# Expert stage of a four-stage transformer kernel: router logits, token counts, row loads, GpSimd queue and statistics rearranged

### Which function is being tuned?

```python
x = x + cross_attention(layernorm(x), ctx, ...)          # stage 3, 16 heads of 128
h = layernorm(x)                                          # stage 4, 4096 tokens of 256
logits = h @ router_w                                     # router_w: 256 x 8
expert_idx = argmax(logits); score = sigmoid(max(logits))
xs = h * score
for e in range(8):
    m = expert_idx == e
    out += where(m, silu(where(m, xs, 0) @ gate_w[e]) * (where(m, xs, 0) @ up_w[e]) @ down_w[e], 0)
shared = silu(h @ shared_gate_w) * (h @ shared_up_w) @ shared_down_w
x = x + out + shared
```

### What does the change do?

The last tile statistics: the aggregation of 28 of the 32 tiles is done by VectorE in the last two tiles of stage 3, and their inverse deviations at its end. Logits: the router weights, padded from 8 to 32 columns with zeros, become the stationary operand in four column tiles, one for each tile of a group; ScalarE copies the result, and one matmul turns it back. Counts: prefix sums over tiles are products with constant 0/1 matrices (`earlier`) in place of VectorE's doubling steps, and the sum over experts is a product with `below` and a reduction. The down product of the last group goes to other banks, after the transposes of the first rows. SyncE issues the first eight row loads ahead of the last two stores to `token_base`. GpSimd runs `drain` after the scatters and three times in the loop, and gathers one tile further ahead. The core of the diff:

```diff
+        EARLY = shared["rstd_ready"] = T - 4
...
+            act.wait_ge(s["mv_done"], EARLY)
+            act.activation(lnv[:, 0:EARLY], mv[:, 0:EARLY, 1], ACT.Ln, bias=eps_col[:, 0:1]).then_inc(s["early_done"], 1)
+            act.wait_ge(s["early_done"], 1)
+            act.activation(rstd[:, 0:EARLY], lnv[:, 0:EARLY], ACT.Exp, scale=-0.5).then_inc(s["early_done"], 1)
+            act.wait_ge(s["early_done"], 2)
...
+            def with_statistics(ch, slot):
+                step(ch, slot)
+                if isinstance(ch.t, int) and ch.t >= T - 2:
+                    n = CHUNKS * (ch.t - T + 2) + ch.c
+                    if n == 0:
+                        dve.wait_ge(s["stat_done"], T - 4)
+                    for t in range(min(CHUNKS * n, EARLY), min(CHUNKS * (n + 1), EARLY)):
+                        dve.bn_aggr(mv[:, t, :], stats[:, t, :]).then_inc(s["mv_done"], 1)
+
+            steps(dve, with_statistics, TAIL)
             dve.wait_ge(s["stat_done"], T)
-            for t in range(T):
+            for t in range(EARLY, T):
...
+            sp.wait_ge(s["router_clear"], 1)
+            sp.dma_start(router[:, :, 0:E1], io["L1_ffn_router_w"].rearrange("(k p) e -> p k e", p=P)).then_inc(s["router_in"], 16)
...
             for g in range(G):
+                if g == G - 2:
+                    all_sent(sp)
+                    for j in range(ROWS):
+                        load_rows(sp, j)
                 sp.wait_ge(s["res_done"], 2 * (g + 1))
                 sp.dma_start(base_view[:, g * GT:(g + 1) * GT, :], x_sb[:, g * GT:(g + 1) * GT, :]).then_inc(s["base_out"], 16)
-            all_sent(sp)
-            for j in range(FIRST_LOADS, NE):
+            for j in range(ROWS, NE):
...
-                for t in range(GT * g, GT * (g + 1)):
-                    for k in range(KD):
-                        mm = pe.matmul(logit[:, t, :], xT[:, k, t * P:(t + 1) * P], router[:, k, :], start=(k == 0), stop=(k == KD - 1))
-                mm.then_inc(s["l_done"], 1)
-
-            transpose_tokens(0)
-            for g in range(1, G):
-                transpose_tokens(g)
-                logits(g - 1)
-            logits(G - 1)
-
-            def gate_up(g):
+                have(pe, s["lT_used"], g - 1)
+                for k in range(KD):
+                    for i in range(GT):
+                        t = GT * g + i
+                        mm = pe.matmul(b_lT[g % 2][i * RP:(i + 1) * RP, 0:P], router[:, k, :], xT[:, k, t * P:(t + 1) * P], start=(k == 0), stop=(k == KD - 1))
+                mm.then_inc(s["lT_done"], 1)
+
+            def turn_logits(g):
+                have(pe, s["lT_used"], g + 1)
+                experts = ident[:, :].rearrange("p (i q) -> p i q", q=RP)[:, :, 0:E1]
+                pe.matmul(logit[:, GT * g:GT * (g + 1), :], lT[:, g % 2, :], experts, start=True, stop=True).then_inc(s["l_done"], 1)
+
+            for g in range(G + 2):
+                if g < G:
+                    transpose_tokens(g)
+                if 1 <= g <= G:
+                    logits(g - 1)
+                if g >= 2:
+                    turn_logits(g - 2)
...
-            def down(g):
+            def down(g, high_low, banks):
...
+            def count_tokens():
+                pe.wait_ge(s["ones_set"], 1)
+                pe.wait_ge(s["route"], CHOSEN)
+                flat = chosen[:, :, :].rearrange("p t e -> p (t e)")
+                for k in range(CK):
+                    mm = pe.matmul(b_c[:, 2 * TE - CK + k:2 * TE - CK + k + 1], flat[:, k * P:(k + 1) * P], ones[:, 0:1], start=True, stop=True)
+                mm.then_inc(s["count_done"], 1)
+
             pe.wait_ge(s["w_split"], 1)
-            gate_up(0)
-            pe.wait_ge(s["c_in"], 16 * 3)
-            pe.wait_ge(s["ones_set"], 1)
-            pe.wait_ge(s["route"], CHOSEN)
-            pe.matmul(b_c[:, 0:T * E1], before_me[:, :], chosen[:, :, :], start=True, stop=True)
-            pe.matmul(b_c[:, T * E1:2 * T * E1], ones[:, :], chosen[:, :, :], start=True, stop=True).then_inc(s["count_done"], 1)
+            gate_up(0, count_tokens)
+            pe.wait_ge(s["c_in"], 16 * 5)
+            pe.wait_ge(s["route"], SCORED + 1)
+            for k in range(CK):
+                pe.matmul(b_c[:, TE:TE + E1], counts[:, k, :], earlier[:, k, TE:TE + E1], start=(k == 0), stop=(k == CK - 1))
+            pe.matmul(b_c[:, 0:TE], before_me[:, :], chosen[:, :, :], start=True, stop=False)
+            for k in range(CK):
+                mm = pe.matmul(b_c[:, 0:TE], counts[:, k, :], earlier[:, k, 0:TE], start=False, stop=(k == CK - 1))
+            mm.then_inc(s["offset_done"], 1)
             with pe.Fori(1, G) as g:
                 gate_up(g)
-                down(g - 1)
-            down(G - 1)
+                have(pe, s["res_done"], 2 * (g - 1))
+                down(g - 1, hg, b_down)
...
+            pe.wait_ge(s["route"], ROUTE)
+            transpose_rows(0)
+            pe.wait_ge(s["silu_done"], KF * G)
+            down(G - 1, xg, b_last)
             pe.wait_ge(shared["experts1_in"], 16 * (2 * KD + KF))
-            pe.wait_ge(s["route"], ROUTE)
-            pe.wait_ge(s["silu_done"], KF * G)
             pe.wait_ge(s["h_done"], KF * G)
-            for j in range(-3, NE + 1):
+            pe.wait_ge(s["res_done"], 2 * (G - 1))
+            for j in range(-2, NE + 1):
...
-            act.preload_act_table_set("natural_log_exp_and_others")
-            norm_scales(act, mv, T, rstd, eps_col, lnv, s["rstd_done"])
+            ready = shared["rstd_ready"]
+            act.activation(lnv[:, ready:T], mv[:, ready:T, 1], ACT.Ln, bias=eps_col[:, 0:1]).then_inc(s["rstd_done"], 1)
+            act.wait_ge(s["rstd_done"], 1)
+            act.activation(rstd[:, ready:T], lnv[:, ready:T], ACT.Exp, scale=-0.5).then_inc(s["rstd_done"], 1)
+
+            def copy_logits(g):
+                have(act, s["lT_done"], g + 1)
+                have(act, s["l_done"], g - 1)
+                act.copy(lT[:, g % 2, :], b_lT[g % 2][:, 0:P]).then_inc(s["lT_used"], 1)
+
             for g in range(G):
                 for k in range(KD):
                     have(act, s["xT_done"], KD * g + k + 1)
                     act.copy(xT[:, k, GTOK * g:GTOK * (g + 1)], b_x[(g % 2) * KD + k][:, :]).then_inc(s["xT_used"], 1)
-                if g == G - 3:
+                if g >= 1:
+                    copy_logits(g - 1)
+                if g == 2:
                     act.wait_ge(s["s_in"], 16 * 3)
                     act.copy(s_w[0][:, :, :], s_raw[:, :, :]).then_inc(s["w_high"], 1)
+            copy_logits(G - 1)
...
-            scaled = (0, 4, 8, 12, 16, 20, 24, 28, 32)
+            scaled = [min(T * g // (G - 1), T) for g in range(G + 1)]
...
-                    have(act, s["down_done"], 2 * g)
-                    act.copy(hg[0][:, f, :], hid[:, f, :]).then_inc(s["h_high"], 1)
+                    have(act, *((s["down_done"], 2 * g) if g < G - 1 else (s["up_done"], KF * G)))
+                    act.copy((hg if g < G - 1 else xg)[0][:, f, :], hid[:, f, :]).then_inc(s["h_high"], 1)
                 if g == 0:
                     act.wait_ge(s["route"], SCORED)
-                scale_tokens(T * g // G, T * (g + 1) // G)
+                scale_tokens(scaled[g], scaled[g + 1])
...
-            dve.memset(ones[:, :], 1.0).then_inc(s["ones_set"], 1)
-            dve.memset(kept[:, :, :], 0.0).then_inc(s["kept_set"], 1)
-            dve.wait_ge(s["rstd_done"], 2)
+            dve.memset(router[:, :, :], 0.0).then_inc(s["router_clear"], 1)
+            ready = shared["rstd_ready"]
             for g in range(G):
                 have(dve, s["xT_done"], KD * (g - 1))
+                if GT * (g + 1) > ready >= GT * g:
+                    dve.wait_ge(s["rstd_done"], 2)
                 for i in range(GT):
                     t = GT * g + i
                     dve.tensor_scalar(xln[:, t % (2 * GT), :], x_sb[:, t, :], mv[:, t, 0:1], rstd[:, t:t + 1], ALU.subtract, ALU.mult).then_inc(s["xln_done"], 1)
-            dve.wait_ge(s["w_high"], 1)
-            dve.tensor_tensor(s_w[1][:, :, :], s_raw[:, :, :], s_w[0][:, :, :].bitcast(F32), ALU.subtract).then_inc(s["w_split"], 1)
+                if g == 0:
+                    dve.memset(ones[:, :], 1.0).then_inc(s["ones_set"], 1)
+                if g == 4:
+                    dve.wait_ge(s["w_high"], 1)
+                    dve.tensor_tensor(s_w[1][:, :, :], s_raw[:, :, :], s_w[0][:, :, :].bitcast(F32), ALU.subtract).then_inc(s["w_split"], 1)
+            dve.memset(kept[:, :, :], 0.0).then_inc(s["kept_set"], 1)
...
+            dve.wait_ge(s["count_done"], 1)
+            did(dve.tensor_copy(counts[:, :, :], b_c[:, 2 * TE - CK:2 * TE].unsqueeze(2).broadcast_to([P, CK, P])))
             hidden(0)
-            dve.wait_ge(s["count_done"], 1)
-            totals = b_c[:, T * E1:2 * T * E1].rearrange("p (t e) -> p t e", e=E1)
-            did(dve.tensor_copy(runs[0][:, :, :], totals))
-            cur, step = 0, 1
```

(156 more changed lines are left out.)

15 lines of the change are left out of this document (5 added, 10 removed).

### Where does the old version spend its time?

One profiled execution on the slowest core, in us unless ns is written; L12 is line 12 of the kernel. 1 busy time (PEld: TensorE's weight loads), 2 busy tenths in 40 slices (PEclk: granted clock), 3 DMA queues, 4 the chain that ended last, 5 costly groups with the idle time before them and its releaser, 6 DMA issues. The chain is left out here.

```text
span 1926.2 us, 48916 instructions
## 1 busy us (share of the span) xinstructions
PE 1729.9 (90%) x17312; PEld 1451.6 (75%) x17312; DVE 1334.4 (69%) x3040; ACT 1179.9 (61%) x2166; POOL 940.5 (49%) x890
## 2 busy tenths in 40 slices
PE   4788888877999998599999999999999999799896
PEld 3666666655888887488888888888888888788564
DVE  5999999966444443587787787777877887455332
ACT  3777777754222322488888888888888887345121
POOL 2666677754000000366666666666666665106564
PEclk9999999978999999799999999999999999779898
DMA  5000000005000000500000000000000000104441
GB/s 160 7 7 5 5 5 5 3 2 179 1 0 0 0 0 2 167 9 14 14 14 14 14 7 14 14 14 14 12 8 14 14 14 7 20 14 138 125 124 58
DMA packets 67332, 59.58 MB, mean 31 GB/s; under 512 B 16347, under 2 KB 63199, under 8 KB 66625
## 3 DMA queue, kind: packets, MB, share of 16 engines
q1 hardware_dynamic: 61840, 45.69, 8.3%
q0 software_dynamic: 5424, 13.01, 2.1%
HBM read 41.85 MB, written 18.65 MB: 31 GB/s over the span
## 5 line engine op out<-in xcount | busy, mean ns | idle before, releaser
L1428 POOL TENSOR_TENSOR c_qk_p<-c_qk,c_zero 128x512 f16<-128x512 f32 x128 | 133.1, 1040 | 266.6 <-PE c_b_t L1214 149.0
L1309 ACT COPY c_qkT<-c_b_t 128x1024 f16<-128x1024 f16 x256 | 255.5, 999 | 0.0
L1358 DVE TENSOR_REDUCE c_ssq<-c_sq 128x4 f32<-128x512 f32 x256 | 173.5, 683 | 84.2 <-ACT c_sq L1292 80.6
L1252 PEld LDWEIGHTS c_b_out<-c_wm,c_pc 128*128 128x128 f32 x1536 | 198.1, 188 | 19.6 <-DVE c_pc L1387 5.8
L1252 PE MATMUL c_b_out<-c_wm,c_pc 128*128 128x256 f32 x1536 | 203.9, 282 | 5.1 <-DVE c_pc L1387 3.3
L1201 PE MATMUL c_b_q<-c_wq,c_xT 128*128 128x512 f32 x768 | 201.9, 399 | 0.0
L1365 DVE SCALAR_TENSOR_TENSOR c_qk<-c_b_k,c_inv,c_gain 128x128 f32<-128x128 f32 x512 | 144.2, 344 | 83.1 <-ACT c_inv L1299 83.1
L1201 PEld LDWEIGHTS c_b_q<-c_wq,c_xT 128*128 128x128 f32 x768 | 146.8, 191 | 34.8
L1243 PE MATMUL c_b_pc<-c_probT,c_ctx_z 128*128 128x128 f32 x1024 | 147.4, 287 | 9.3 <-issue 5.1
L841 ACT ACTIVATE b_sg<-b_gate 128x512 f32<-128x512 f32 x64 | 38.3, 599 | 191.1 <-PE b_gate L779 191.0
L1430 POOL TENSOR_TENSOR c_qk_p<-c_qk,c_qk_p 128x512 f16<-128x512 f32 x128 | 151.1, 1181 | 0.0
(11 more groups left out here) (284 smaller groups left out, 4557.0 us busy)
## 6 DMA issues: line engine op xcount, KB each, us to landing
expert_rows_in<-blank_row SPq DMA_DIRECT2D x39, 128.5 KB, 2.9
d_ring<-expert_rows_in SPq DMA_DIRECT2D x36, 128.5 KB, 2.1
x_sb<-in_x SPq DMA_DIRECT2D x4, 1024.0 KB, 9.0
c_ctx_z<-in_ctx SPq DMA_DIRECT2D x64, 64.0 KB, 2.3
token_base<-x_sb SPq DMA_DIRECT2D x8, 512.0 KB, 3.1
a_ctx<-in_ctx SPq DMA_DIRECT2D x32, 64.0 KB, 1.8
next_weights<-in_L_xattn_Wo SPq DMA_DIRECT2D x1, 2048.0 KB, 8.3
next_weights<-in_L_xattn_Wq SPq DMA_DIRECT2D x1, 2048.0 KB, 12.6
```

The source lines that it names most:

```text
L1252: mm = pe.matmul(b_out[:, 0:D], pc[a][:, h, :], wm[b][:, ch.c * CH + h, :], start=(ch.c == 0 and h == 0 and m == 0), stop=(ch.c == CHUNKS ...
L1309: act.copy(qkT[:, i, :, :, :].rearrange("p a h n -> p (a h n)"), b_t[i][:, :].bitcast(F16)).then_inc(s["t_used"], 1)
L1358: dve.tensor_reduce(ssq[:, i * CH:(i + 1) * CH], sq[:, i, :].rearrange("p (h d) -> p h d", d=HD1), AX.X, ALU.add).then_inc(s["ssq_done"], 1)
L1428: pool.tensor_tensor(high[:, 0], qk[:, 0, :], zero[:, :].broadcast_to([P, CH * HD1]), ALU.add).then_inc(s["q_high"], 1)
```

### What were the times without the change?

| what | us |
|---|---|
| time, median of 3 runs (1928.21 to 1931.89) | 1929.58 |
| the profiled execution: its own time | 1928.03 |
| the profiled execution: span of the trace | 1926.2 |
| expert stage: ScalarE's table load starts | 1659.74 |
| expert stage: first normalisation starts (VectorE) | 1661.66 |
| expert stage: first transpose starts (TensorE) | 1663.09 |
| two `gate_up` of the shared expert one after the other start | 1742.56 and 1751.01 |
| last `gate_up` of the shared expert ends | 1773.54 |
| first matmul of the expert loop starts | 1792.25 |
| TensorE busy in the stretches 1663 to 1704 / 1792 to 1914 | 40.91 of 41.00 / 119.44 of 122.00 |
| GpSimd busy in 1792 to 1914 | 77.81 |

### What was expected?

TensorE, at a granted clock of 0.50, was taken to bound the expert stage's first stretch. Handover 3.4, logits 14, counting 4, entry 7 and tail 5 sum to 33.4 us, so 1896 us, 1879 to 1911 in 8 of 10 cases.

### Faster or slower?

The edit saved 2.3% of the run time.

| | before | after |
|---|---|---|
| time, median (before 1928.21 to 1931.89, after 1883.89 to 1888.59) | 1930.32 us | 1886.13 us |
| ratio after / before, 95% interval | | 0.9772, 0.9755 to 0.9789 |
| the profiled execution: own time / span | 1928.03 / 1926.2 us | 1887.11 / 1885.3 us |

The kernel became 44.2 us faster. The two traces differ by 40.9 us, because this execution of the kernel after came 4.3 us later to the end of stage 3: its first tile statistics of that stage start at 852.92 us, those of before at 848.70, ahead of everything that the change touches. From that first tile to the last, stage 3 takes 807.9 us in both traces.

A forecast was written before the change was run, and what follows sets the result against it.

The forecast's parts named there:

- Logits: Expert stage, eight groups of router logits: column tiles side by side save about 16 us, two or three return; 14 us taken.
- some more is saved: Logits stretch: extra saving if the denser stream also raises TensorE's clock; no size given.
- two or three: Logits stretch: us of the 16 that come back, as the first group's split can't hide behind the last logits.
- The 1.2 us: Logits stretch: forecast cost per group of logits and turning back at the same clock, if the column tiles overlap.
- The rival: Follow-up with old logits put back: short handover idle gives clock 1.0, stretch 21 to 24 us, kernel 1888 to 1891 us.
- Handover: Stage 3 to expert stage: 28 of 32 aggregations leave, 1.9 us; no wait behind table load, about 1.5; 3.4 us.
- Counting: First three gate_up, 28.8 us against 8.45 us a step later: VectorE's doubling steps stood in it; 4 us saved.
- Entry into the loop: Before the expert loop: scatters end sooner, so row loads start sooner, and the last down product fills the wait; 7 us.
- the last down product fills the wait: Entry into the expert loop: second reason for the 7 us, TensorE working while it waits for the first rows.
- Tail: Last scatter's issue to span's end, 11.6 us: GpSimd's final drain supposed part of it, shortened by earlier drains; 5 us.
- The expert loop: Loop over experts: claimed to stay at TensorE's pace, with no saving in the sum.
- The way to the other side: Logits and loop: tiles serial at halved clock cost 5 us, drains hold TensorE some 5 us each; about 1935 us; slower 0.04.

### Why was the prediction right about the direction and the range, and short by ten microseconds?

The forecast was 33.4 us saved, 1896 us; measured were 44.2 us, 1886.13 us, inside the range of 1879 to 1911. **The main cause is the router's logits, and in them TensorE's clock.** The old form (tokens stationary, eight columns moving, sixteen instructions and eight transposes a group) ran at a granted clock of 0.50, 1.2 GHz, for 40 us, though TensorE was busy for 40.91 of 41 us. In the new form it is at 0.99 to 1.00, 2.4 GHz, after the first groups. With the logits alone put back in the kernel after, it took 1906.05 us and a window of 37 us stood at 0.50; it had then only 22.6 of the 44.2 us left against the kernel before. With the new logits alone in the kernel before, that took 1909.79 us in place of 1928.66. These are 21.6 and 18.9 us, near the 20.7 us that the traces show for the stretch.

- **Logits, forecast 14 us, measured 20.7.** This step missed. It summed at the same clock, 1.8 us of transposes and 1.2 us of logits and turning back a group, and put a higher clock down as "some more is saved", without a number. The old stream at full clock was seen once: 1.79 us of logits and 0.93 of transposes, 2.72 us a group. So of the 5.01 us a group cost before, an estimated 2.29 are the clock (18.3 us for eight groups), and from 2.72 to the new 1.82 is the new form (7.2 us). Some 5 us come back: 1.5 us since the first transposes and logits of the new form still run at 0.50, 0.9 us of waiting while VectorE splits the weights, and 2.6 us for the split of the first group in the open (1680.80 to 1683.44). That return was forecast as "two or three". The 1.2 us was too low as well: at 0.50 the sixteen new instructions took 1.01 us, and turning back, 0.34 us at full clock, would take an estimated 0.7. That is 0.5 us a group or 4 us in all, so without the higher clock the step would have come out at an estimated 10 us, below its 14: two errors partly cancelled.
- **Do the column tiles run side by side?** The prediction counted on it. Written to one column tile, the same sixteen instructions took 1.86 us, in four column tiles 0.57 us, 3.3 times faster. With one tile the kernel took 1901.51 us, 15.4 us more than the kernel after (17.0 when each is set against the kernel before timed beside it), and its stretch was 15.0 us longer; 1.29 x 8 = 10.3 us are the tiles and 0.64 x 8 = 5.1 the dearer turning back. That run also swapped the order of the products, and its share was not measured. "TensorE: Matmul & The Clock Gate" of the Trainium skill (Part 3, measured speedup) gives 2.38 times for three column tiles. The trace agrees in kind, with 3.3 times for four.
- **Why the clock was low.** The rival, that the idle time at the handover (7.0 us before, 3.4 after) decides, fell: the short handover with the old logits stayed at 0.50, the long one with the new logits rose within 3.7 us of the first transpose. With the old logits the clock even fell back from full while TensorE worked without a gap. The same page of the Trainium skill (Part 1) has matmuls run at 2.4 GHz once a cold start is over; by that, and by the 2.72 us of a group at full clock, the old stretch would have cost an estimated 8 x 2.72 = 22 us. Here the measurement decides: it cost 40.4 us. What exactly in the old products kept the clock down is not settled. No run changed the transposes, and in two traces, one with the new and one with the old logits, full clock was granted right behind sixteen transposes that took 3.7 us at 0.50; behind the same sixteen it stayed at 0.50 in the trace of the kernel before and in that with the old logits put back. Whether the old stream rises for a moment differs between executions of one program: a second trace with the same program up to the expert loop took 37.3 us for the stretch in place of 40.4.
- **Handover, forecast 3.4 us, measured 3.7.** 28 of 32 aggregations gone from a 2.22 us block, and no wait for the table load. Stage 3 itself did not grow.
- **Counting, forecast 4 us, measured 2.8 between the first and fourth `gate_up`.** The step set the 28.8 us against three later steps of 8.45 us and read the difference as VectorE's. But the stretch holds three `gate_up` and only two `down` products, some 22.5 us of work at the later prices (5.6 and 2.85 us), and the clock was in it. With the new logits alone and the old counting the same stretch took 27.7 us in place of 28.8, since the first `gate_up` no longer began at 0.50 (5.83 us in place of 7.03). That leaves about 1.6 us for the counting.
- **Entry into the loop, forecast 7 us, measured 6.9** (18.87 to 11.95 us from the last but one `down` product to the first expert matmul). The number came out, but one of its two reasons did not, so it is luck in part. That the scatters end earlier is nearly all of it: the first row load starts 12.6 us after the start of that `down` product before and 4.9 us after. That "the last down product fills the wait" failed: TensorE stands idle for 4.08 us before the rows, and the product runs behind them, 4.37 us at a slow clock. With the old order of loads and the last `down` product put back the gap was 12.77 us and the kernel took 1888.53 us; by the traces the new order is worth 0.8 us in the gap and some 3 us of slow first products, which the times alone do not resolve.
- **Tail, forecast 5 us, measured 8.8.** The mechanism held, the term was too small. With the four drains alone in the kernel before, the tail fell from 12.5 to 3.8 us and the kernel from 1928.66 to 1919.14 us. GpSimd paused 2.9 to 4.6 us at each drain of the loop and TensorE did not wait for it.
- **The expert loop, forecast to stay as it was, measured 1.1 us shorter.** The first expert product took 3.33 us before and 1.72 after, since the last `down` product now bears the slow time behind the idle wait: with that product put ahead of the wait again the first expert product took 3.77 us. This stood in no step.
- **The way to the other side** (tiles one after the other at half the clock, drains that hold TensorE for 5 us each) did not come about in any of its parts.

One part of the measured difference does not belong to the change. In the kernel before, the fourth `gate_up` took 7.39 us at a clock that dipped to 0.59 (1733 to 1736 us). In the kernel before with only the drains added, which come later, it took 5.83 us behind the same wait, and with the new logits alone 5.84. So some 1.6 us of the 8.2 us between the fourth `gate_up` and the loop are a difference between executions. The handover, the counting and the scatters' part of the entry were read from the traces and not put back one by one.

### What carries over to other kernels?

Look at the granted clock of each stretch before costing a change in it: where TensorE is fully busy at 0.50, its unchanged instructions (here the transposes, 1.80 to 0.91 us a group) may halve too when a stream of thin products is turned around, so forecast both cases and weigh them. Price a tail by the same token: 12.5 us behind the last indirect DMA of GpSimd was for the most part closing work that drains inside a loop with slack took off the end. A gain that two traces show must be checked against their drift ahead of the change, here 4.2 us, and against a second trace of the same program: it showed that 1.6 us behind the first matmuls, and up to 3.1 us in the stretch of the logits, differ from execution to execution. Whether work fills a wait is read from its place in the program order: the last `down` product stood behind the wait for the rows, of which 4.08 us stayed empty.

### What did the runs show of the hardware that was not expected?

- A TensorE that was busy for 37.00 of 37 us stayed at a granted clock of 0.50, and a stream of the same kind brought it down from full: 0.93 in one window of 4 us, 0.50 in the 29.5 us behind it.
- Four column tiles of 32 columns took sixteen instructions with 128 moving f32 columns in 0.57 us, 0.036 us each, against 1.86 us in one tile.
- GpSimd paused at each drain of the loop, but the count of indirect DMAs since the one before does not set how long: 4.03, 3.69 and 2.56 us after 30, 26 and 16 of them in the kernel after, and 3.36, 4.57 and 2.90 us after 29, 26 and 16 in the kernel before with the drains alone, each with up to 0.7 us that would have been waited anyway. That the end of a kernel pays something of the same kind is what the fall from 12.5 to 3.8 us suggests; the drain at the end has no row of its own.
